# Cross-attention and expert FFN: when context tiles are loaded and expert weights split

## The edit

There are three context tiles, `ctx3`, and two semaphores that alternate. In turns 1 to 6 SP loads the tile of the next turn's batch, as its first DMA of the turn; tiles 0 and 1 are loaded in turn 0 as before. It waits for the V product of three batches before the one that it loads, which is the same wait as before in each turn. `up_h` and `up_l` are made in turn 3, `dn_h` and `dn_l` in turn 4, in four pieces of 288 columns: ACT's after the exponential of ticks 1, 4, 7, 10, POOL's after the mask of ticks 2, 5, 8, 11. `spr` is made in turn 5 in four pieces of 256 columns at ticks 2, 4, 7, 9. What stood after the last ticks of turns 4 and 5 is gone.

```diff
-        ctx2 = [sb(f"ctx{s}", [E, S], F32) for s in range(2)]
+        ctx3 = [sb(f"ctx{s}", [E, S], F32) for s in range(3)]
+        def weight_piece(turn, t, unit):
+            if turn.at not in (3, 4) or t % 3 != unit:
+                return None
+            w = NCH * P // 4
+            return turn.at - 3, slice(w * (t // 3), w * (t // 3) + w)
 # SP
+            def load_ctx(c):
+                sp.wait_ge(v_ps, count(c - 2))
+                sp.dma_start(ctx3[c % 3][:, :], ctx_t[:, c * S:(c + 1) * S]).then_inc(ctx_in[c % 2], 16)
-                if c is not None and not (isinstance(c, int) and c < 2):
-                    sp.wait_ge(v_ps, count(c - 1))
-                    load_ctx(c, turn.side(0), ctx_in)
+                if c is not None and 1 <= c < NB - 1:
+                    load_ctx(c + 1)
 # POOL, in tick t after select
+                    piece = weight_piece(turn, t, 2)
+                    if piece is not None:
+                        which, cols = piece
+                        pool.wait_ge(w_hi, 4 * which + t // 3 + 1)
+                        lo_part((up_l, dn_l)[which], (up_f, dn_f)[which], (up_h, dn_h)[which], cols).then_inc(w_lo, 1)
 # POOL, after the last tick
-                if turn.at == 4:
-                    pool.wait_ge(w_hi, 1)
-                    lo_part(up_l, up_f, up_h).then_inc(w_lo, 1)
-                if turn.at == 5:
-                    pool.wait_ge(w_hi, 2)
-                    lo_part(dn_l, dn_f, dn_h).then_inc(w_lo, 1)
 # ACT, in tick t after the exponential, ahead of read_pv, project and the rest
+                    piece = weight_piece(turn, t, 1)
+                    if piece is not None:
+                        which, cols = piece
+                        act.wait_ge(ff_in, 16 * 5)
+                        nc.scalar.copy((up_h, dn_h)[which][:, cols], (up_f, dn_f)[which][:, cols]).then_inc(w_hi, 1)
+                    if turn.at == 5 and t in (2, 4, 7, 9):
+                        if t == 2:
+                            act.wait_ge(pads_set, 1)
+                        cols = slice(2 * (2, 4, 7, 9).index(t), 2 * (2, 4, 7, 9).index(t) + 2)
+                        nc.scalar.copy(spr[0:2 * NR, P * cols.start:P * cols.stop],
+                                       spr_b[0:2 * NR, cols, :].rearrange("p c e -> p (c e)")).then_inc(spr_set, 1)
 # ACT, after the last tick
-                if turn.at == 4:
-                    act.wait_ge(ff_in, 16 * 5)
-                    nc.scalar.copy(up_h[:, :], up_f[:, :]).then_inc(w_hi, 1)
-                    act.wait_ge(pads_set, 1)
-                    nc.scalar.copy(spr[0:2 * NR, :], spr_b[0:2 * NR, :, :].rearrange("p c e -> p (c e)")).then_inc(spr_set, 1)
-                if turn.at == 5:
-                    nc.scalar.copy(dn_h[:, :], dn_f[:, :]).then_inc(w_hi, 1)
 # PE, project and the V product
-                if isinstance(c, int) and c < 2:
-                    pe.wait_ge((ctx_in, ctx1_in)[c], 16)
-                else:
-                    pe.wait_ge(ctx_in, 16 * c)
+                pe.wait_ge(ctx_in[c % 2], 16 * (c // 2 + 1))
 # PE, first expert chunk
-                        pe.wait_ge(w_lo, 2)
-                        pe.wait_ge(spr_set, 1)
+                        pe.wait_ge(w_lo, 8)
+                        pe.wait_ge(spr_set, 4)
```

More of the change, by code:

```diff
@@ L197, in xattn_moe_kernel @@
         w_hi, w_lo, spr_set = sem("w_hi"), sem("w_lo"), sem("spr_set")
-        ctx_in, ctx1_in = sem("ctx_in"), sem("ctx1_in")
+        ctx_in = [sem(f"ctx_in{s}") for s in range(2)]
         qk_ps, qk_hi, qk_less = sem("qk_ps"), sem("qk_hi"), sem("qk_less")
@@ L304, in load_x @@
                 sp.dma_start(x2[:, tiles, :], x_v[:, tiles, :]).then_inc(x_in[q], 16)
-            def load_ctx(c, side, done):
-                start = c * S
-                sp.dma_start(ctx2[side][:, :], ctx_t[:, bass.ds(start, S)]).then_inc(done, 16)
+            def load_ctx(c):
+                sp.wait_ge(v_ps, count(c - 2))
+                sp.dma_start(ctx3[c % 3][:, :], ctx_t[:, c * S:(c + 1) * S]).then_inc(ctx_in[c % 2], 16)
             load_x(0)
@@ L344, in turn_of @@
                 c = turn.batch(0)
-                if c is not None and not (isinstance(c, int) and c < 2):
-                    sp.wait_ge(v_ps, count(c - 1))
-                    load_ctx(c, turn.side(0), ctx_in)
+                if c is not None and 1 <= c < NB - 1:
+                    load_ctx(c + 1)
                 if c == 0:
-                    load_ctx(0, 0, ctx_in)
+                    load_ctx(0)
                     load_x(1)
-                    load_ctx(1, 1, ctx1_in)
+                    load_ctx(1)
                     for dst, src in ((id_b, ident_bf), (fut, future)):
@@ L972, in project @@
                 c = turn.batch(0)
-                if isinstance(c, int) and c < 2:
-                    pe.wait_ge((ctx_in, ctx1_in)[c], 16)
-                else:
-                    pe.wait_ge(ctx_in, 16 * c)
+                pe.wait_ge(ctx_in[c % 2], 16 * (c // 2 + 1))
                 wait_bank(turn, BANK_A, "qk")
-                mm(psum[:, BANK_A, S:2 * S], wk_sb[:, :], ctx2[turn.side(0)][:, :], start=True, stop=True)
+                mm(psum[:, BANK_A, S:2 * S], wk_sb[:, :], ctx3[c % 3][:, :], start=True, stop=True)
                 if isinstance(c, int):
@@ L1020, in turn_of @@
                         for a in range(QB):
-                            last = mm(psum[:, BANK_A, P * a:P * a + P], ctx2[turn.side(1)][:, P * a:P * a + P], wv_sb[:, :],
+                            last = mm(psum[:, BANK_A, P * a:P * a + P], ctx3[c % 3][:, P * a:P * a + P], wv_sb[:, :],
                                       start=True, stop=True)
```

## The computation

```python
q = (layernorm(x) @ Wq.T + bq);  k = (ctx @ Wk.T + bk);  v = (ctx @ Wv.T + bv)
A = where(causal, einsum('bhqd,bhkd->bhqk', q, k) / sqrt(8), -inf)
x = x + einsum('bhqk,bhkd->bhqd', softmax(A), v) @ Wo.T + bo
xt = layernorm(x)
gate = top-4 of softmax(xt @ router_w.T), zero elsewhere
shared = einsum('tse,she->th', gelu(einsum('th,seh->tse', xt, shared_up)), shared_down)
routed = einsum('tre,rhe->th', gelu(einsum('th,reh->tre', xt, routed_up)) * gate, routed_down)
out = x + shared + routed
```

## Where the time went without the edit

| | us |
|---|---|
| median of 3 runs | 226.51 |
| lowest and highest | 225.4, 226.7 |
| the profiled execution | 225.0 |
| its span in the profile | 223.0 |

### Profiler output for the unedited kernel

How to read it: one execution, slowest core, us unless ns; L and a number is a source line. 1 busy time by engine, 2 the same in 40 slices (tenths; PEclk the granted TensorE clock), 3 DMA queues, 4 the chain that set the end, 5 groups by cost and what they waited for, 6 DMA issues and landing times.

```text
span 223.0 us, 4896 instructions
## 1 busy us (share of the span) xinstructions
PE 188.8 (85%) x1610; PEld 138.3 (62%) x1610; DVE 169.8 (76%) x456; ACT 143.2 (64%) x276; POOL 96.2 (43%) x178
## 2 busy tenths in 40 slices
PE   0629788869999978978999999886969989999992
PEld 0316565557777746756676776455848858787871
DVE  4599978619689859959989996227968688787781
ACT  2261365726586885875777768875867976777661
POOL 5789029906457577577566565732202000000000
PEclk9999999958999999999999999999999999999999
DMA  4523333830332311312312210100000010010011
GB/s 128 155 70 99 82 95 84 259 101 19 97 84 55 105 44 50 103 47 50 99 54 75 78 31 3 31 6 24 3 1 0 3 50 0 0 47 0 0 48 47
DMA packets 23735, 12.97 MB, mean 58 GB/s; under 512 B 4696, under 2 KB 23400, under 8 KB 23712
## 3 DMA queue, kind: packets, MB, share of 16 engines
q1 hardware_dynamic: 23040, 12.52, 20.4%
q10 hardware_dynamic: 576, 0.13, 0.3%
q0 software_dynamic: 96, 0.03, 0.1%
HBM read 3.86 MB, written 1.05 MB: 22 GB/s over the span
## 4 chain that ended last, share of the span: by engine, by line
PE 49%; DVE 16%; SPq 9%; issue 8%; ACT 7%; POOL 5%; DMA 5%; POOLq 0%; DVEq 0%; ACTq 0%
SPq L328 6%; DVE sb_mx L765 5%; PE psum L955 5%; PE psum L937 3%; PE psum L874 3%; PE psum L871 3%; PE psum L914 3%; PE psum L872 3%; PE psum L856 3%; PE psum L858 3%; PE psum L857 3%; DMA sb_ctx<-in_ctx_t 2%; PE psum L863 2%; PE psum L921 2%; PE psum L918 2%
## 5 line engine op out<-in xcount | busy, mean ns | idle before, releaser
L765 DVE TENSOR_REDUCE sb_mx<-psum 128x2 f32<-128x512 f32 (+1 forms) x96 | 62.8, 678 | 10.3 <-PE psum L921 8.1
L577 ACT ACTIVATE sb_probs<-psum 128x512 f32<-128x512 f32 x96 | 55.8, 602 | 20.7 <-PE psum L937 19.0
L422 POOL TENSOR_SCALAR_AFFINE_SELECT sb_probs<-sb_probs 128x256 f32<-128x256 f32 (+1 forms) x96 | 45.2, 487 | 36.5 <-ACT sb_probs L577 35.8
L656 DVE TENSOR_TENSOR sb_probs<-sb_probs,psum 128x512 f32<-128x512 f32 x32 | 21.9, 683 | 10.1 <-ACT sb_probs L521 9.8
L521 ACT ACTIVATE sb_probs<-psum 128x512 f32<-128x512 f32 x36 | 21.5, 600 | 12.0 <-PE psum L858 11.9
L914 PE MATMUL psum<-sb_qk_op 96*128 96x256 bf16 x128 | 26.0, 286 | 0.0
L937 PE MATMUL psum<-sb_qk_op 128*128 128x256 bf16 x128 | 24.8, 276 | 0.9 <-ACT sb_probs L577 0.7
L663 DVE TENSOR_TENSOR sb_hid_l<-sb_probs,sb_hid_h 128x512 fp32r<-128x512 f32 x36 | 24.7, 685 | 0.3
L527 ACT CAST sb_hid_h<-sb_probs 128x512 fp32r<-128x512 f32 x36 | 22.2, 616 | 2.9 <-DVE sb_probs L656 2.9
L911 PE MATMUL psum<-sb_fut,sb_id_b 128*128 128x256 bf16 x64 | 18.4, 287 | 5.3 <-issue 4.4
L955 PE MATMUL psum<-sb_probs,sb_v_op 128*32 128x256 f32 x256 | 20.5, 391 | 0.8 <-ACT sb_o_raw L552 0.8
(11 more groups left out here) (114 smaller groups left out, 390.0 us busy)
## 6 DMA issues: line engine op xcount, KB each, us to landing
sb_qk_op<-sb_qk SPq DMA_DIRECT2D x96, 64.0 KB
sb_ctx<-in_ctx_t SPq DMA_DIRECT2D x8, 128.0 KB, 2.4
sb_num<-sb_o_raw SPq DMA_DIRECT2D x8, 128.0 KB, 2.1
out<-sb_o_raw SPq DMA_DIRECT2D x4, 256.0 KB, 2.3
sb_x<-in_x SPq DMA_DIRECT2D x3, 256.0 KB, 4.2
sb_up_f<-in_rup_t SPq DMA_DIRECT2D x1, 512.0 KB, 3.6
sb_dn_f<-in_rdown SPq DMA_DIRECT2D x1, 512.0 KB, 4.4
sb_x<-in_x SPq DMA_DIRECT2D x2, 128.0 KB, 3.4
```

The lines of the kernel that those rows point to most:

```text
L422: nc.gpsimd.affine_select(out=v, in_=v, compare_op=ALU.is_ge, fill=0.0, base=0, pattern=[[0, v.shape[1]], [1, P]], channel_multiplier=-1). ...
L577: nc.scalar.activation(probs[g][:, u * BANK:(u + 1) * BANK], psum[:, BANK_S + n % SB, :], ACT.Exp, scale=float(DH) ** -0.5).then_inc(s_exp, 1)
L656: nc.vector.tensor_tensor(hid[buf[k]], gel[buf[k]], psum[:, 3 + k % 2, :], ALU.mult)\
L765: nc.vector.tensor_reduce(dst, src, AX, ALU.max).then_inc(m_max, 1)
```

## Forecast, written ahead of the run

No engine alone bounds the kernel: turn 3's tile wait, blocks ending turns 4 and 5, and SP's queue matter. Terms -4.8 - 1.6 + 0.4 + 0.5 = -5.5 us take the median 226.51 to 221.0, range 218.4 to 223.9.

## Timing with the edit

Faster: a run takes 2.6% less time than it did.

The kernel after the change takes 219.45 us (median of four runs, 218.31 to 220.4), beside 225.95 us for the kernel before on the same chip; the ratio is 0.974 [0.969, 0.979], 2.6% faster. The two medians lie 6.5 us apart; by the ratio it is 5.8 us on 225.95. The profiled execution's span went from 223.0 us to 217.7, by 5.3 us.

A forecast was written before the change was run, and what follows sets the result against it.

The forecast's parts named there:

- Casts off the ends: Ends of turns 4 and 5: removing the block of big casts gives -4.8 us, bounds -4.5 and -5.1.
- One more load in SP's queue: Turn 1: loading tile 2 shifts everything behind SP's gapless stretch by +0.5 us, bounds 0 and 0.5.
- Turn 3: Turn 3: the context tile's wait becomes ACT's wait for weights until 46.4; exponential 2 at 48.1, gain 1.6 us.
- the whole stall back: Rival for turn 3: low clock stays away and later ticks catch up, -4.1 there, -8.0 in all, 218.5; chance 0.10.
- Pieces on ACT: Turns 4 and 5: ACT's cast pieces, 0.41 us for 288 columns, cost +0.4 us together, bounds 0 and 3.1.
- Pieces on POOL: Turn 4: POOL's 0.85 us pieces hold up small DVE operations, +0.5 us, nothing in turn 3; bounds 0 and 2.6.
- three suspected lines: DVE lines 751, 703 and 705, standing by a POOL piece at ticks 2, 5 and 11 of turn 4.
- The sign that the prediction named: Turn 4 on DVE: line 751 or 703 should show one long value.
- The wait only changes its name: Rival: turn 3 gives nothing because ACT's wait replaces the tile's; -3.4 us, 223.1; chance 0.20.
- The pieces on the path: Rival: ACT's pieces in turns 4 and 5 and three DVE holds cost 3.1 and 2.6; 225.8; 0.14 with no effect.
- The other side: Rival: all eight POOL pieces in turns 3 and 4 hold DVE full length, 7.6 us; +1.6, 228.1; chance 0.04.

The follow-up runs named there:

- e1: The kernel before with the three context tiles alone, casts left at the ends of turns 4 and 5; 221.81 us, ratio 0.988.
- e2: The kernel after with the two context tiles and loads of the kernel before, the pieces kept; 221.56 us, ratio 0.986.
- e4: The kernel after with context tile 2 loaded in turn 0, behind the loads of x; 220.75 us, ratio 0.981.
- e8: e7 with the edits of e4 and e5 added; 216.61 us, ratio 0.959.
- e7: The kernel after with the five weight loads issued in turn 0, behind the loads of x; 217.82 us, ratio 0.960.
- r_after: The unchanged kernel after, run once more; 219.86 us, ratio 0.978.
- e9: The kernel after with ACT's pieces of turn 3 waiting only for the two loads of up_f; 218.95 us, ratio 0.977.
- e6: The kernel after without POOL's eight subtractions, up_l and dn_l filled with zeros in turn 1, ACT's pieces kept; 220.42 us.
- e5: The kernel after with POOL's tick 11 piece waiting until DVE has split that tick's maxima; 220.53 us.
- e10: e8 with POOL's tick 5 piece moved to tick 6, behind the low part of the router's input; 216.12 us, ratio 0.962.

## Looking back

### Why the prediction came out

*Casts off the ends, -4.8.* Right, and with the mechanism as told. e1 against e2 and after shows that the stretches of turns 5 and 6 depend on the casts alone, and the two clean turns set what is left: turn 6 came down to 14.59, beside 14.55 as the mean of the clean ones.

*One more load in SP's queue, +0.5.* Right. SP's timeline after shows the issue in turn 1, in front of the spreads:

```profile
15.61 0.44 SPq L315 DMA_DIRECT2D sb_ctx<-in_ctx_t  x1
16.17 3.94 SPq L335 DMA_DIRECT2D sb_qk_op<-sb_qk  x6
```

e4 takes it out and stands 0.45 earlier at turn 3, e8 0.41 earlier than e7.

*Turn 3, -1.6.* Right step by step for the profiled execution: ACT's wait ended at 46.60 (46.4 predicted), exponential 2 started at 48.13 (48.1), PE stopped 2.24 us (about 2), and the output projection came at 58.44 (58.2), a gain of 1.39. The question of the clock, left out of the term, was answered by the trace: it fell again. But r_after shows that this step stands on an edge. With the landing 1 us earlier the term is 3.3 instead of 1.4. The prediction took the 5.4 us of one landing as a fixed number, and it is one draw. That the profiled execution hit this term so closely is luck in part.

The bound of 4.1 for "the whole stall back" was the right size: e1 measured 4.04. What I had not seen is that the next bound stands directly behind it. The prediction named the weights as what would stand in the way; e1, e7 and e9 show that, with the weights out of the way, SP's spreads and the landing of the denominators hold turn 3 between 55.6 and 56.7, with POOL's hold on lines 713 and 715 in e9's part of it.

*Pieces on ACT, +0.4.* Too dear. They take 0.42 to 0.43 us (0.41 predicted), and e6, which has only these, runs turns 4 and 5 in 28.93 us, no longer than two clean ones. The term is 0 in the net: ACT's free 4 us held them all.

*Pieces on POOL, +0.5 by holding DVE.* The right mechanism and too small. The groups of the page after (count, busy us, mean ns) give 0.85 and 0.84 us a piece, as predicted:

```profile
L418 POOL TENSOR_TENSOR sb_dn_l<-sb_dn_f,sb_dn_h 128x288 fp32r<-128x288 f32 x4 | 3.4, 854 | 0.0
L418 POOL TENSOR_TENSOR sb_up_l<-sb_up_f,sb_up_h 128x288 fp32r<-128x288 f32 x4 | 3.3, 835 | 0.0
```

They cost 29.84 - 28.93 = 0.91 us. One of the three suspected lines was it, 705 at tick 11, for 0.56 (e5). The sign that the prediction named did not come: line 751 takes 0.43 us as before, and line 703 at tick 5 of turn 4, whose 0.55 us was the evidence, takes 0.17. The remaining 0.36 us (e8 and e10 against e6) came by ways that the prediction did not follow; one that the traces show is that POOL's displaced work stands beside DVE's line 733, and how much of the 0.36 that is stays open. Nor are the pieces of turn 3 free, for which the prediction took nothing: in e9 one holds line 713 (0.76 us), and in the kernel after, where the weights are waited for, the same line takes 0.17. With ACT's 0 the two terms are 0.9 as predicted, in another split; against the clean turns it is +0.74. That the sum held here is a compensation of two errors of 0.4.

The Trainium skill (SBUF — State Buffer, "SBUF: two separate sides") says that a VectorE operation with two SBUF inputs and a GpSimd one that reads SBUF contend for a shared port pair, and that the one that starts first holds it for the whole instruction while the other waits. The traces agree: line 714, which reads two SBUF tiles, ends with the POOL piece beside which it started, 0.73 instead of 0.17 us, and e5 wins 0.56 by making POOL go second.

*The sum.* -5.5 predicted, -5.3 in the span, -5.8 by the ratio. Term by term at turn 7: casts -4.8, turn 3 with the start -1.4, pieces +0.74, together -5.46 against the measured -5.40.

*The rivals.* "The wait only changes its name" (-3.4) falls: PE's work in front of the stop did come forward. "The whole stall back" (-8.0) is out of reach of this change, yet r_after comes within 0.8 us of e1's turn 3. "The pieces on the path" falls with e6: 0 for ACT's pieces and 0.91 for POOL's, where it had 3.1 and 2.6. "The other side", all eight pieces at full length, falls: POOL's pieces cost 0.91 us over turns 4 and 5, and not 7.6.

### What to carry to other kernels

A wait that is removed uncovers the next one. Do each half of a change alone and read one fixed instruction a turn (here the output projection): that shows what each half is worth, and where the other takes it back. Run the unchanged kernel again as well: the stretches repeated within 0.03 us, and the place of a turn that waits for a landing did not repeat within 1.9. Where a helper engine shares something with a busy one, place its work by what the busy engine does beside it and follow what it displaces too: a wait that cost POOL 0.39 us made the turn 0.56 us shorter. And issue loads before the queue is busy (e8, with all three edits: 4.1% against 2.6%).

### What the runs showed of the hardware

**The clock as a source of spread.** Windows of the kernel after, around a pause of PE between two expert chunks:

```profile
157.00:161.00 4.00, 1.81 (x10) 1.27 (x9) 2.56 (x7) 2.81 (x5) 0.46 (x2) 1.00 0.00 0
161.00:165.00 4.00, 4.00 (x21) 3.27 (x20) 3.93 (x12) 2.58 (x5) 0.95 (x2) 1.00 0.01 2
```

Windows of r_after, at the same place of the program:

```profile
156.00:160.00 4.00, 1.81 (x11) 1.33 (x10) 3.46 (x9) 2.29 (x5) 0.46 (x2) 1.00 0.01 2
160.00:164.00 4.00, 4.00 (x12) 3.08 (x12) 2.66 (x9) 1.64 (x4) 0.95 (x2) 0.58 0.00 0
```

In both PE is busy 1.81 of 4 us, and its stop there is 2.19 us long. In one the clock then stays at 1.00, in the other it is 0.58, TensorE gets through 12 matmuls instead of 21, and the rest behind turn 7 is 101.74 us instead of 100.24. Why the one and not the other stays open. It is worth 1.5 us, 0.7% of the kernel, and explains why 0.45 us of e4 can't be read from a median.

**DVE beside POOL.** Short operations are held too. A 128x16 operation of 0.17 us took 0.73 beside a subtraction on POOL, and four normalisations took 3.76 instead of 1.11 us beside two fills on POOL (e6). Beside two DMA issues of POOL alone the same four took 1.11 (after). DVE's maxima, which read PSUM, took 0.68 us beside a piece and without one (at 70.71 in after, beside the piece at 70.73, 0.67).

**A landing isn't a constant.** Context tiles need 5.30 us from issue to landing behind the weights and 2.4 in the median of the kernel after; the last weight load of the same kernel, issued at 40.87 and 40.76, ended ACT's wait at 46.60 in one execution and 45.60 in another.
